# A graph-attention kernel on one core: the gather pairs wait for the column scored three chunks back instead of four, and elu is put together from two wide operations on the Vector engine instead of three

## What was changed

Two edits, both in `conv`.

The wait before gather pair j of chunk c is for column j of chunk c-3 to be scored; it was c-4. Since chunk c is gathered when SP has loaded its `rec`, that is in the iteration that scores chunk c-3, the awaited column is one of the running iteration, where it was one of the iteration before.

Elu is `max(h, 0) + (x - 1)`, put in place of part 3 in column 2 by DVE, and later `min(exp(h), 1) + part 3`. ACT takes exp of h itself, not of min(h, 0); it waits for `z_done` (h is complete) and for `resid` of two chunks before (the slot of `e` is free) in place of `e_in`. The wide operations on DVE are two where they were three: the addition in column 4 (third conv: column 3) is gone, the minimum in column 2 has become a scalar_tensor_tensor with two tensor inputs, and `resid` is raised one column earlier (third conv: three).

```diff
-                        wait(pool, scored, c.count(J, j + 1 - 4 * J), passed)
+                        wait(pool, scored, c.count(J, j + 1 - 3 * J), passed)
...
                         if j == 4 and c1.there:
-                            act.wait_ge(e_in, c1.count(1, 1))
-                            act.activation(e[:, c1.slot(2)], e[:, c1.slot(2)], ACT.Exp).then_inc(e_out, 1)
+                            act.wait_ge(z_done, c1.count(J, J))
+                            wait(act, resid, c1.count(1, -1))
+                            act.activation(e[:, c1.slot(2)], part(c1, 2), ACT.Exp).then_inc(e_out, 1)
...
                         if j == (0 if last else 3) and c2.there:
                             dve.wait_ge(e_out, c2.count(1, 1))
-                            res_(dve.scalar_tensor_tensor(v, v, 0.0, e[:, c2.slot(2)], ALU.max, ALU.add))
+                            res_(dve.scalar_tensor_tensor(v, e[:, c2.slot(2)], 1.0, part(c2, 3), ALU.min, ALU.add))
+                            dve.nop().then_inc(resid, 1)
...
                         if j == 2 and c1.there:
                             small.at(c1)
-                            small(dve.tensor_scalar(e[:, c1.slot(2)], part(c1, 2), 0.0, None, ALU.min))
-                            dve.nop().then_inc(e_in, 1)
+
+                            small(dve.scalar_tensor_tensor(part(c1, 3), part(c1, 2), 0.0, part(c1, 3), ALU.max, ALU.add))
                             small.end()
-                        if j == (3 if last else 4) and c2.there:
-                            res_(dve.tensor_tensor(v, v, part(c2, 3), ALU.add))
-                            dve.nop().then_inc(resid, 1)
```

More of the change, by code:

```diff
@@ L1436, in conv @@
         coef_done, state_done, z_done, begun = [sem(n) for n in ("coef_done", "state_done", "z_done", "begun")]
-        e_in, e_out, resid = [sem(n) for n in ("e_in", "e_out", "resid")]
+        e_out, resid = [sem(n) for n in ("e_out", "resid")]
         wgt_done, resid_done, root_done, root2_done = [sem(n) for n in ("wgt_done", "resid_done", "root_done", "root2_done")]
```

## The program it belongs to

```python
x = _layer_norm(x, ln_in_g, ln_in_b)
for l in range(3):                      # three convolutions
    q, k, v = x @ Wq[l] + bq[l], x @ Wk[l] + bk[l], x @ Wv[l] + bv[l]   # two heads of 128
    alpha = (q[tgt] * (k[src] + e)).sum(-1) / sqrt(128)
    a = softmax of alpha over the edges of each target node
    h = segment_sum((v[src] + e) * a).mean over heads + x @ Wskip[l] + bskip[l]
    h = jax.nn.elu(h)                   # h if h > 0, else exp(h) - 1
    x = _layer_norm(x + h, ln_g[l], ln_b[l])
```

## The kernel as it stood

| | us |
|---|---|
| median of 3 runs | 8420.64 (8418.51 to 8432.3) |
| the profiled execution's own time | 8428.44 |
| its span | 8426.7 |
| DVE busy in the span | 6384.5 (76%) |
| POOL busy | 5271.0 (63%) |
| PE busy | 5053.7 (60%) |
| ACT busy | 4769.5 (57%) |

### Profiler output for the unedited kernel

One profiled execution on the slowest core, in us unless ns is written; L12 is line 12 of the kernel. 1 busy time (PEld: TensorE's weight loads), 2 busy tenths in 40 slices (PEclk: granted clock), 3 DMA queues, 4 the chain that ended last, 5 costly groups with the idle time before them and its releaser, 6 DMA issues. The chain is left out here.

```text
span 8426.7 us, 131750 instructions
## 1 busy us (share of the span) xinstructions
PE 5053.7 (60%) x25679; PEld 3602.0 (43%) x25679; DVE 6384.5 (76%) x29393; ACT 4769.5 (57%) x13649; POOL 5271.0 (63%) x5272
## 2 busy tenths in 40 slices
PE   4003333268888588888476766756980087766671
PEld 1002222256666366666254444534550065555450
DVE  9717777568888578888488888885768778777775
ACT  0017888657777467777366666663544356656562
POOL 7767777377777177766275555515764377777772
PEclk7555555589999789999688888877995598888885
DMA  3335656334444144444143333324646533333330
GB/s 102 101 99 116 130 130 129 86 112 149 146 141 146 69 131 148 148 142 143 58 130 124 124 124 124 125 96 138 203 164 224 169 101 110 105 99 107 100 102 27
DMA packets 480697, 1036.42 MB, mean 123 GB/s; under 512 B 226925, under 2 KB 232236, under 8 KB 479878
## 3 DMA queue, kind: packets, MB, share of 16 engines
q1 hardware_dynamic: 316102, 720.08, 26.6%
q0 software_dynamic: 163904, 309.78, 13.8%
HBM read 557.39 MB, written 472.92 MB: 122 GB/s over the span
## 5 line engine op out<-in xcount | busy, mean ns | idle before, releaser
L1513 POOL DMA_INDIRECT xs<-tab,rec x1176 | 1156.0, 983 | 907.5 <-DMA rec<-meta 448.4
L1515 POOL DMA_INDIRECT xd<-tab,rec x1176 | 1157.3, 984 | 358.4 <-issue 341.7
L1598 ACT ACTIVATE z<-p_a 128x512 f32<-128x512 f32 x1176 | 698.2, 594 | 652.0 <-PE p_a L1453 639.1
L1592 ACT ACTIVATE st<-xs,cb 128x128 f32<-128x128 f32 x2352 | 804.9, 392 | 352.1 <-DVEq L1703 352.1
L1453 PE MATMUL p_a<-ident,st 128*128 128x128 f32 x2352 | 529.9, 310 | 658.9 <-DVE st L1665 656.3
L1665 DVE SCALAR_TENSOR_TENSOR st<-st,cg 128x128 f32<-128x128 f32 x2352 | 720.3, 347 | 113.6 <-DVE norm L691 49.0
L1547 PE MATMUL p_y<-w_qk,xt 128*128 128x258 f32 x2352 | 792.3, 422 | 0.7 <-ACT xt L1583 0.5
L1544 PE MATMUL p_a<-w_own,xt 128*128 128x256 f32 x2352 | 780.4, 417 | 12.4 <-ACT xt L1583 12.2
L1453 PEld LDWEIGHTS p_a<-ident,st 128*128 128x128 f32 x2352 | 286.8, 151 | 1053.0 <-DVE st L1665 1001.0
L1654 DVE CUSTOM_DVE_ANT_0 junk<-p_y,xs 128x129 f32<-128x129 f32 x2352 | 583.2, 285 | 107.5 <-PE p_y L1547 105.0
L1457 PE MATMUL p_m<-w_val,z 128*128 128x128 f32 x2352 | 612.6, 345 | 0.0
(11 more groups left out here) (693 smaller groups left out, 16944.2 us busy)
## 6 DMA issues: line engine op xcount, KB each, us to landing
states<-st SPq DMA_DIRECT2D x168, 910.0 KB
own<-tab SPq DMA_DIRECT2D x168, 448.0 KB
tab<-o SPq DMA_DIRECT2D x168, 448.0 KB
in<-tab SPq DMA_DIRECT2D x168, 448.0 KB
runs<-run SPq DMA_DIRECT2D x112, 448.0 KB, 3.0
res<-out SPq DMA_DIRECT2D x112, 448.0 KB
tab<-out SPq DMA_DIRECT2D x112, 448.0 KB
angles<-st SPq DMA_DIRECT2D x56, 532.0 KB
```

Of the source, the lines that this page charges most:

```text
L1513: pool.indirect_dma_start(xs[:, i, j, 0:D], None, table, bass.IndirectOffsetOnAxis(ap=rec[:, i, SRC, j : j + 1], axis=0)).then_inc(got_in[ ...
L1515: pool.indirect_dma_start(xd[:, i, j, :], None, table, bass.IndirectOffsetOnAxis(ap=rec[:, i, PLACE, j : j + 1], axis=0)).then_inc(got_in[ ...
L1592: ins = act.activation(state_of(r, j)[:, h, :], xs[:, c.slot(UB), j, 0:D], ACT.Copy, scale=co.b[:, c.slot(2), h, j : j + 1])
L1598: act.activation(z[:, c.slot(RING), j, :], p_a[two(c, j)][:], ACT.Copy).then_inc(st_copied, 1)
```

## Timing with the edit

Run time went down by 2.4%.

The changed kernel takes 8224.48 us (median of 8 runs, 8217.62 to 8230.58), the kernel before beside it 8422.83 (8 runs, 8418.51 to 8432.3): a ratio of 0.9763, with a 95% interval from 0.9752 to 0.9774. That is 198 us less where 182 were forecast, and 16 us under the forecast of 8240. The profiled executions took 8428.4 before and 8231.7 us after; their spans are 196.7 us apart.

What follows compares the result with a forecast made beforehand. DVE's in-order work was taken as the bound, with POOL close behind in the first two convs. Gain 203 - 12 - 4 - 5 = 182 us from 8428.4 gives 8246, forecast 8240 us; overall range 8197 to 8305.

Steps and rivals of the forecast that it cites:

- That DVE's order is the path: In all three convs DVE's in-order work sets the pace, so the removed addition's saving passes through whole.
- The full price: Removed addition with its landing: 1.23 us a chunk in the first two convs, 1.17 in the third, 203 us.
- The starts: First ten iterations of the first two convs save only 0.6 us each: 12 us off, 4 more for the third.
- POOL's floor: POOL's gathers, issued without pause, take 17.92 us a chunk, a floor for any conv's iteration.
- The rival that POOL becomes the bound: First two convs: gathers of 18.8 to 19.0 us a chunk would cut the gain, giving 8278 to 8296 us; chance 0.15.
- The overlap: Third conv: gathers beside columns 5 and 6 lengthen the small copy L1234, costing 0 to 13 us, taken as 5.
- The rival that PE's clock gains: First two convs: less PE idling raises its clock, DVE reaches 17.92 us, 36 us more gain, 8204; chance 0.1.
- PE's wait behind the statistics: First two convs: PE's wait for DVE's `add_state` after the statistics falls from 1.80 to about 0.6 us.
- The minimum's replacement at no cost: Column 2: the two-tensor form takes as long as the minimum, 1.078 us; cost taken as 0, under 2 us in all.
- the page's rule: Skill page: one-source fp32 tensor_scalar makes two results a cycle, so replacing the minimum returns 91 us; set aside, chance 0.03.
- The gather wait at nothing: POOL's changed wait costs and gains 0; in the third conv scores release pairs, spread over the iteration.
- Exp from `z`: ACT's exp reading `z` instead of `e` stays at 937 ns, cost 0; twice the time, uncovered, would cost 158 us.

Runs made afterwards that it cites:

- spare_z4: Changed kernel plus an unneeded two-tensor 128x896 addition on DVE in column 4 of each chunk: 8433.01 us, ratio 0.9995 to the kernel before.
- spare_z1: Changed kernel plus the same unneeded two-tensor 128x896 addition on DVE, but in column 1: 8431.4 us, ratio 0.9994 to the kernel before.
- gate_two: Changed kernel with gather pairs waiting for the column scored two chunks back instead of three: 8224.58 us, ratio 0.9753 to the kernel before.
- gate_alone: Kernel before with only the gather wait changed to three chunks back, elu as before: 8433.94 us beside 8430.18, ratio 1.0004.
- min_in_z: Kernel before with the minimum and its exp written to part 1 of `z` instead of `e`, matching layouts: 8371.66 us beside 8430.18, ratio 0.9930.
- pool_adds: Changed kernel; in the third conv POOL adds ln_b to `res` ahead of a chunk's gathers and DVE omits that addition: 8419.76 us beside 8425.53.
- elu_alone: Changed kernel with the old gather wait of four chunks back, so only elu is new: 8231.11 us, ratio 0.9759 to the kernel before.
- shifted: Changed kernel with 24 empty DVE instructions ahead of each conv's loop: 8220.87 us, ratio 0.9753 to the kernel before.
- pool_adds_late: As `pool_adds`, with POOL's addition two chunks later in POOL's order: 8294.3 us, ratio 0.9833 to the kernel before.
- pool_adds_c3: As `pool_adds_late`, with POOL's addition behind the chunk's third pair of gathers: 8314.16 us, ratio 0.9859 to the kernel before.
- pool_adds_end: As `pool_adds_late`, with POOL's addition behind the chunk's last pair of gathers: 8316.54 us, ratio 0.9857 to the kernel before.

## Looking back

### Why the prediction was right

**That DVE's order is the path** held, and `spare_z4` and `spare_z1` show it from the other side: an operation of the same size, put back, costs the whole gain. The reasoning from the earlier trace rows was right in its conclusion and too fine in its picture. It divided an iteration into a part where PE and DVE are level and one where PE waits. Column 1 turned out to cost as much as column 4.

**The sum, conv by conv.** With starts and overlap taken off, the forecast was 63, 63 and 56.5 us. Measured, each with what follows its last start, it is 64.8, 70.5 and 62.4, less the 1.0 by which the first conv starts later. The whole, 196.7, is 15 over the forecast of 182. It came so near in part by luck, since several terms were missing or mis-sized and they cancel in part:

**The full price**, 1.23 and 1.17 us a chunk, 203 in all, is right for the first two convs as a distance between neighbours: the reciprocal starts 0.24 us after `add_own`, where the addition did. For the third the rows give 1.49, and (59.6 + 2.8) / 56 = 1.11 came through.

**Two waits that the sum left out.** Before, DVE waited for a landing behind the removed addition; now `resid` is raised right behind L1736, and DVE waits for that one's landing. Before and after, whole program:

```profile
L1221 DVE TENSOR_TENSOR cf<-cex,rec 128x14 f32<-128x14 f32 x168 | 29.4, 175 | 15.4 <-DVE norm L691 11.1 <-DVE z L1746 0.6
L1221 DVE TENSOR_TENSOR cf<-cex,rec 128x14 f32<-128x14 f32 x168 | 29.0, 173 | 35.3 <-DVE z L1736 22.5 <-DVE norm L691 11.4 <-issue 1.4
L1671 DVE SCALAR_TENSOR_TENSOR z<-p_m,rec,z 128x128 f32<-128x128 f32 x1176 | 399.7, 340 | 64.0 <-PE p_m L1458 63.3
L1672 DVE SCALAR_TENSOR_TENSOR z<-p_m,rec,z 128x128 f32<-128x128 f32 x1176 | 399.5, 340 | 43.8 <-PE p_m L1458 43.4 <-DVE z L1736 0.2
```

The new wait is 22.5 us, 0.20 a chunk of the first two convs. In the third it stands before L1215, 6.9 us (0.12 a chunk), which is part of the 0.38 that didn't come through; where the rest of that went isn't shown. So 29 us of the 203 came back. Against them DVE waits 20 us less for PE's `p_m`, all of it in the first two convs: from 21.5 to 17.0 us in the first, from 25.6 to 9.7 in the second, the one that gained the most.

**The starts**, 12 + 4 us. In the first conv the first ten iterations took 185.2 us and take 182.8: 2.4 less, where 6.3 was allowed, so a start gives up 9.9 and not 6. The other 45 took 880.7 and take 821.6: 1.31 each, more than 1.23. The two misses nearly cancel. The steady iteration was to be 18.3 us, and its mean is 821.6 / 45 = 18.26, but of other parts than thought: 17.8 us, and a pause at each eighth (last section).

**POOL's floor**, 17.92 us a chunk, held: in the kernel after POOL issues 272 pairs from 2000.9 to 2692.6, 17.9 us a chunk, and waits only 5.9 us of it for scores. DVE's iterations take 18.4 there with their pauses (147.6 us for eight), so POOL's lead grows. The rival that POOL becomes the bound comes close all the same: in the first conv PE waited for gathers 18 times and 72.6 us, the last time after 2000, where it was 8 times and 56.3 before, so the stretch that POOL paces is nearly twice the ten iterations allowed. After it the rival fails: in `gate_two` POOL waits 18.4 us for scores from 2100 to 2720, PE doesn't wait for a gather, and the conv takes 1002.8 us (1714.3 to 2717.1).

**The overlap**, 5 us, was 0: L1234 stayed at 171 ns. It was read from a difference of the first two convs against the third and ascribed to POOL's gathers, and the gathers moved without it.

**The rival that PE's clock gains** came true in the clock, 0.96 for 0.93, and not in the time: the forecast's iteration held, and `spare_z1` beside `spare_z4` shows no gain with the clock. PE's wait behind the statistics was to shrink by the whole 1.23 us, to 0.6; it shrank to 1.1 to 1.2, and why by that much isn't traced. PE is still the one that waits, which is what the argument needed.

**The minimum's replacement at no cost** was right in its size, 1084 against 1078 ns. The reason given beside it, that the trace doesn't bear out the page's rule, was incomplete: the rule has a condition of layout, this minimum failed it, and with it met the operation takes 698 ns. The equal means of 1078 were read rightly as a fact of this kernel and wrongly as a fact of the operation.

**The gather wait at nothing** was right, by `gate_alone`, and its signs in the profile were those foretold: releases by scores in the third conv, pairs spread. **Exp from `z`** was right at 938 ns.

### What to carry to other kernels

When one engine's ordered list sets the pace, price a removed operation at the distance between its neighbours' starts; slack seen on the partner engine at one place was no cover here, in either of two places. Then ask which wait for a landing moves to another operation: here that gave 29 us of 203 back. Before giving up a one-source fp32 operation on DVE, look at whether source and destination have the same shape of rows: here that alone was worth 59 us. Where DVE sets the pace, don't hand its surplus to POOL as two-tensor arithmetic: POOL took 2.1 us for what DVE did in 1.1, and DVE stood still meanwhile.

### What the runs showed of the hardware

**A two-tensor operation on POOL stops DVE's.** By the rows above, an operation of DVE with two inputs that meets POOL's addition of 2.1 us takes 2.4 to 2.5 us more, with 896 elements (3.59 for 1.08) or with 7 (2.60 for 0.17). POOL's gathers did nothing of the kind to L1234, a copy, in the third conv.

**The loop's end costs DVE a pause that changes with the code.** The loop body holds eight chunks, and ahead of DVE's first instruction of a body there is a pause that in most laps nothing in the profile ends. In the first conv after:

```profile
2047.70 0.17 DVE L1681 COPY xs<-rec 128x7 f32<-128x7 f32 x1 [7.30 <-issue]
...
2195.26 0.17 DVE L1681 COPY xs<-rec 128x7 f32<-128x7 f32 x1 [5.35 <-issue]
...
2342.92 0.17 DVE L1681 COPY xs<-rec 128x7 f32<-128x7 f32 x1 [5.25 <-issue]
```

The rows are eight iterations apart, 147.6 us; without the pause of 5.3 that is 17.8 us an iteration. From 1900 to 2700 such pauses sum to (groups of L1681 after, and L1680 before):

```profile
L1681 DVE COPY xs<-rec 128x7 f32<-128x7 f32 x43 | 7.2, 168 | 23.3 <-issue 23.1
```

```profile
L1680 DVE COPY xs<-rec 128x7 f32<-128x7 f32 x40 | 6.6, 164 | 11.2 <-issue 8.0 <-ACT st L1592 3.1
```

In the kernels with the instruction count of before (`gate_alone`, `min_in_z`) each conv has 11 to 12 us of idle time ahead of this line. (The wait for gathers at a conv's first iteration is left out here.) In those with another count one conv of the three has 21 to 23 (in `pool_adds` two have over 20): the first in the changed kernel, `elu_alone`, `gate_two`, `shifted`, `pool_adds_late`, `pool_adds_c3` and `pool_adds_end`, the second in `spare_z1`, the third in `spare_z4`. So about 11 us more come with the changed code and not with the gather wait, since `elu_alone` has them too, and 24 empty instructions don't move them. Which property of the code decides what conv pays wasn't found.
